# Windowed attention: each block of x read once into a ring of eleven, three transposes a tile

### What does this kernel compute?

```python
xw  = windows of _gn(x): 7 rows x 11 columns, so N = 77 tokens; 512 windows, C = 192
qkv = xw @ qkv_w + qkv_b                      # 8 heads of 24
attn = softmax(q k^T / sqrt(24)); out = attn @ v
out = out @ proj_w + proj_b                   # windows put back in place
return x + out
```

### What does the change do?

- A ring `x_ring` of eleven blocks takes the place of `x_stat`, `y_blk` and the input side of `x_norm`. Each block is read once and serves the statistics, the normalising and the residual; DVE adds the output into it in place, and it is stored from there.
- Blocks 0 to 7 are loaded by window column, eight transfers each (blocks 0 to 3 half by ACT, half by SP), all others in one transfer by SP at slot 8c - 61, which waits for the store of block c - 11. ACT stores a block in one transfer at slot 8c + 24; the last block in four pieces.
- `x_norm` and `x_split` hold three steps instead of two blocks.
- The low part of channels 128 to 191 stands beside their high part in one chunk (B_BOTH), so a tile has three chunks and three transposes. A fourth plane of `xT` (B_ONE) has ones in its lower half, written once, and in the upper half a copy by POOL of the high rows of B_BOTH. The weights are split to match: the products and their count stay.
- SP loads the small weights before its part of x. DVE normalises block 0 step by step, between the splits.
- Statistics: three a slot for the second half of an image, from later slots on; the sums, deviations and squares of an image come a slot later, squares and second moments in one slot. `v_all` has three buffers instead of four.

```diff
@@
-STAT_PIECES = [(0, 6), (6, 5)]
+RING, STEP_BUFS = 11, 3
+LOAD_LEAD = 8 * RING - 27
@@ def stat_groups(slot)
-                at = first + n // 2 if g > 1 else (h * GROUPS + n) // 5 - 3
+                at = base - 47 + n // 2 if h == 0 else base - 31 + n // 3
+                if g == 1:
+                    at = (h * GROUPS + n) // 5 - 3
...
-M1, DEV, SQ, DEV2, M2, ROOT, NEWTON, RSTD = 21, 20, 19, 18, 17, 16, 15, 14
+M1, DEV, SQ, DEV2, M2, ROOT, NEWTON, RSTD = 20, 19, 18, 18, 17, 16, 15, 14
@@ helpers
+        def column(c, w):
+            return x_ring[ROWS * w:ROWS * (w + 1), c % RING, :, :].rearrange("p c d -> p (c d)")
+        def whole(c):
+            return x_ring[:, c % RING, :, :].rearrange("p c d -> p (c d)")
+        def ring_step(s):
+            t0, n = STEP_TILES[s % PAIRS]
+            return x_ring[:, s // PAIRS % RING, t0:t0 + n, :]
@@ SP, start
             sp.wait_ge(pool_const, 2)
...
+            for row in (CB, CB + ROW_G):
+                sp.dma_start(bias_in[row:row + 1, :], b_row).then_inc(dma_rows, 16)
...
+            for c in range(BLOCKS_IMG):
+                for w in range(NWC // 2, NWC):
+                    load_x(c, w)
+            sp.wait_ge(dma_x[2], landed(2))
+            for c in range(BLOCKS_IMG, 2 * BLOCKS_IMG):
+                for w in range(NWC):
+                    load_x(c, w)
@@ SP, loop (the y_blk and x_stat loads go)
+                c, r = divmod(i + LOAD_LEAD, PAIRS)
+                if r == 0 and 2 * BLOCKS_IMG <= c < BLOCKS:
+                    reach(sp, dma_out[c % RING], 16 * (c // RING))
+                    sp.dma_start(whole(c), x_blk[c, :, :, :]).then_inc(dma_x[c % RING], 16)
@@ POOL, loop
+                    if n == PAIRS:
+                        pool.wait_ge(dve_x0, PAIRS)
...
-                    nc.gpsimd.tensor_tensor(x4, x4, of_group(mean_all, g, tiles), ALU.subtract).then_inc(pool_centred, 1)
+                    nc.gpsimd.tensor_tensor(x4, raw, of_group(mean_all, g, tiles), ALU.subtract).then_inc(pool_centred, 1)
...
-                    nc.gpsimd.tensor_copy(xs[:, :, HI2:LO], xs[:, :, CA:CH])
-                    nc.gpsimd.tensor_tensor(xs[:, :, LO:ONE], x_step(x_norm, x_s), xs[:, :, 0:CH], ALU.subtract)\
-                        .then_inc(pool_x, 1)
+                    minus(xs[:, :, CH:LO_A], xn[:, :, CA:CH], xs[:, :, CA:CH])
+                    minus(xs[:, :, LO_A:], xn[:, :, 0:CA], xs[:, :, 0:CA]).then_inc(pool_x, 1)
+                x_s = i - 1 + X_LEAD
+                if exists(x_s):
+                    pool.wait_ge(act_xT, x_s + 1)
+                    t0, n = STEP_TILES[x_s % PAIRS]
+                    by_tile = xT[parity(x_s)][0:CB, :, 0:COLS].rearrange("p k (v c r) -> p k v c r", v=WINS, c=WIN_W)
+                    nc.gpsimd.tensor_copy(by_tile[:, B_ONE, :, t0:t0 + n, :], by_tile[:, B_BOTH, :, t0:t0 + n, :]).then_inc(pool_xT, 1)
@@ ACT, start and loop
+            for c in range(BLOCKS_IMG):
+                for w in range(NWC // 2):
+                    nc.scalar.dma_start(column(c, w), x_blk[c, w, :, :]).then_inc(dma_x[c % RING], 16)
...
+                c, r = divmod(i - P_LAG - PAIRS, PAIRS)
+                if r == 0 and 0 <= c < BLOCKS - 1:
+                    act.wait_ge(dve_out, PAIRS * (c + 1))
+                    nc.scalar.dma_start(out_blk[c, :, :, :], whole(c)).then_inc(dma_out[c % RING], 16)
@@ DVE
-                last = nc.vector.bn_stats(stat6[g % 2][:, h, n, :], x_stat[h][:, :, GCH * n:GCH * (n + 1)])
+                a, b = sorted((one % RING, two % RING))
+                last = nc.vector.bn_stats(stat6[g % 2][:, h, n, :], x_ring[:, a:b + 1:b - a, :, GCH * n:GCH * (n + 1)])
...
+            normalise(0)
+            normalise(1)
             for step in range(2, PAIRS):
-                split_rest(step)
+                split_low(step - 2)
+                normalise(step)
+            split_low(PAIRS - 2)
+            split_low(PAIRS - 1)
@@ PE, loop
                     reach(pe, act_xT, min(v // PAIRS * PAIRS + PAIRS, N_PAIRS))
+                    reach(pe, pool_xT, min(v // PAIRS * PAIRS + PAIRS, N_PAIRS))
...
-                        for chunk in range(4):
-                            at = (4 * c + chunk) * PART
+                        for chunk in range(3):
+                            at = (3 * c + chunk) * PART
```

More of the change, by code:

```diff
@@ L62 @@
 LOG_SHIFT = math.log(64.0)
-A_HI, B_HI2, A_LO, B_LO1 = range(4)
+A_HI, B_BOTH, A_LO, B_ONE = range(4)
 STAT = 512 - 4 * GROUPS
-HI2, LO, ONE = CH, CH + CB, 2 * CH + CB
+LO_A = CH + CB
 def exists(index, limit=N_PAIRS):
@@ L76, in stat_groups @@
         base = g * PAIRS_IMG
-        for h, first in ((0, base - 53), (1, base - 37)):
+        for h in range(2):
             for n in range(GROUPS):
-                at = first + n // 2 if g > 1 else (h * GROUPS + n) // 5 - 3
+                at = base - 47 + n // 2 if h == 0 else base - 31 + n // 3
+                if g == 1:
+                    at = (h * GROUPS + n) // 5 - 3
                 if at == slot:
@@ L120, in window_attention @@
         exp_scale, out_scale, exp_shift = sb("exp_scale", [128, 1]), sb("out_scale", [128, 1]), sb("exp_shift", [128, 1])
-        x_stat = [sb(f"x_stat{h}", [PART, HALF, CH]) for h in range(2)]
         stat6 = [sb(f"stat6_{p}", [PART, 2, GROUPS, 6]) for p in range(2)]
@@ L127, in window_attention @@
         st_dev, st_sq = sb("st_dev", [PART, 2, GROUPS, 2]), sb("st_sq", [PART, 2, GROUPS, 2])
-        x_norm = [sb(f"x_norm{p}", [PART, TILES, CH]) for p in range(2)]
-        x_split = [sb(f"x_split{p}", [PART, TILES, 4 * CA], F16) for p in range(2)]
-        y_blk = [sb(f"y_blk{p}", [PART, TILES, CH]) for p in range(2)]
+        x_ring = sb("x_ring", [PART, RING, TILES, CH])
+        x_norm = [sb(f"x_norm{p}", [PART, 2, CH]) for p in range(STEP_BUFS)]
+        x_split = [sb(f"x_split{p}", [PART, 2, 3 * CA], F16) for p in range(STEP_BUFS)]
         xT = [sb(f"xT{p}", [128, 4, COLS + PAD], F16) for p in range(2)]
@@ L172, in window_attention @@
         dma_inv_all = [sem(f"dma_inv_all{p}") for p in range(INV_BUFS)]
-        dma_x = [[sem(f"dma_x{p}_{k}") for k in range(len(PIECES))] for p in range(2)]
-        dma_y = [[sem(f"dma_y{p}_{k}") for k in range(len(PIECES))] for p in range(2)]
-        dma_out = [[sem(f"dma_out{p}_{k}") for k in range(len(PIECES))] for p in range(2)]
-        dma_stat = [sem(f"dma_stat{p}") for p in range(2)]
+        dma_x = [sem(f"dma_x{p}") for p in range(RING)]
+        dma_out = [sem(f"dma_out{p}") for p in range(RING)]
+        dma_last = sem("dma_last")
         dma_w, dma_rows, dma_bias = sem("dma_w"), sem("dma_rows"), sem("dma_bias")
@@ L245, in _, with load_x @@
                 sp.dma_start(p32[ROW_G * g:ROW_G * g + HD, :, :], p_rows[g, :, :, :]).then_inc(dma_rows, 16)
-            b_row = qkv_b.rearrange("(a c) -> a c", a=1)
-            for row in (CB, CB + ROW_G):
-                sp.dma_start(bias_in[row:row + 1, :], b_row).then_inc(dma_rows, 16)
-            for h in range(2):
-                sp.wait_ge(stat_read, h + 1)
-                for n in range(2):
-                    sp.dma_start(x_stat[h][:, n * TILES:(n + 1) * TILES, :].rearrange("p c d -> p (c d)"),
-                                 x_rows[BLOCKS_IMG + 2 * h + n, :, :]).then_inc(dma_stat[h], 16)
+            sp.dma_start(bp[:, :], proj_b.rearrange("(a c) -> a c", a=1).broadcast_to([128, CH])).then_inc(dma_w, 16)
+            def load_x(c, w):
+                sp.dma_start(column(c, w), x_blk[c, w, :, :]).then_inc(dma_x[c % RING], 16)
+            for c in range(BLOCKS_IMG):
[5 more added lines that the diff above has]
+                    load_x(c, w)
             sp.wait_ge(dve_bp, 1)
@@ L305, in _ @@
                                     base=0, pattern=[[-1, 128]], channel_multiplier=1).then_inc(pool_const, 1)
-            for p in range(2):
-                nc.gpsimd.memset(x_split[p][:, :, ONE:], 1.0)
             pool.wait_ge(weights_big, 1)
@@ L318, in minus @@
                 return nc.gpsimd.tensor_tensor(out, a, b, ALU.subtract)
-            low, r96, v = slice(CB, 128), slice(CB + ROW_G, 128), slice(2 * CH, 3 * CH)
+            top, r96, v = slice(0, CB), slice(CB + ROW_G, 128), slice(2 * CH, 3 * CH)
             pool.wait_ge(act_w, 1)
@@ L401, in by_head @@
                 return w[rows, 0:2 * CH].rearrange("p (h d) -> p h d", d=HD)
-            top, low, v = slice(0, CB), slice(CB, 128), slice(2 * CH, 3 * CH)
+            low, v = slice(CB, 128), slice(2 * CH, 3 * CH)
             act.wait_ge(dve_scales, 1)
```

131 lines of the change are left out of this document (46 added, 85 removed).

### What did one profiled run look like?

The page is one execution under the profiler, slowest core; times in us unless marked ns, Lnnn a source line. Parts: engine busy times, 40 slices in busy tenths (PEclk is TensorE's granted clock), DMA queues, the critical chain, the costliest instruction groups (busy, mean ns, idle before and its releaser), DMA issues.

```text
span 1529.9 us, 84594 instructions
## 1 busy us (share of the span) xinstructions
PE 1361.8 (89%) x36832; PEld 1210.0 (79%) x36832; DVE 1047.8 (68%) x2227; ACT 1025.4 (67%) x1912; POOL 977.4 (64%) x1532
## 2 busy tenths in 40 slices
PE   0489899999998999999999989998999989999995
PEld 0377788888887888888888878887888878888884
DVE  5677677677766766777667866777667766666662
ACT  1567677766776677776767766776667666767761
POOL 0546766677665766767667776777667576767433
PEclk9999999999999999999999999999999999999997
DMA  7233344444444444444444443544433333433333
GB/s 211 69 95 88 112 114 129 120 118 124 108 128 100 115 129 104 129 107 132 111 114 134 113 108 108 132 123 116 116 99 97 98 95 89 106 95 93 85 84 105
DMA packets 129892, 170.36 MB, mean 111 GB/s; under 512 B 46898, under 2 KB 101490, under 8 KB 128628
## 3 DMA queue, kind: packets, MB, share of 16 engines
q1 hardware_dynamic: 98292, 100.59, 26.8%
q10 hardware_dynamic: 31232, 64.35, 14.0%
HBM read 132.04 MB, written 31.54 MB: 107 GB/s over the span
## 4 chain that ended last, share of the span: by engine, by line
PE 77%; DVE 8%; issue 6%; ACT 3%; POOL 3%; DMA 2%; SPq 1%; ACTq 0%; POOLq 0%; DVEq 0%
PE ps_a L698 13%; PE ps_b L698 13%; PE ps_q L698 11%; PE ps_k L698 11%; PE ps_a L731 10%; PE ps_s L744 8%; PE ps_s L758 5%; PE ps_k L826 4%; PE ps_q L793 3%; DVE neg_max L632 2%; POOL st_root L336 2%; DVE stat L495 2%; ACT probs L469 1%; DMA bias_in<-in_qkv_b 1%; DVE st_dev L510 1%
## 5 line engine op out<-in xcount | busy, mean ns | idle before, releaser
L632 DVE TENSOR_REDUCE neg_max<-ps_s 77x16 bf16<-77x1232 f32 x256 | 369.6, 1444 | 221.9 <-PE ps_s L758 221.1
L371 POOL TENSOR_TENSOR oT_lo<-o,oT_hi 128x308 f16<-128x308 f32 x256 | 193.7, 756 | 321.1 <-ACT oT_hi L463 321.1
L469 ACT ACTIVATE probs<-ps_s,exp_shift,exp_scale 77x1232 f32<-77x1232 f32 x256 | 349.2, 1364 | 9.9 <-PE ps_s L744 9.1
L731 PE MATMUL ps_a<-probs,v_all 77*32 77x77 f32 x8192 | 200.6, 234 | 41.1 <-issue 39.8
L452 ACT ACTIVATE v_all<-ps_a 77x384 f32<-77x384 f32 x256 | 124.9, 488 | 166.5 <-PE ps_a L698 166.4
L698 PE MATMUL ps_a<-wv_hiA,xT 128*128 128x192 f16 x1024 | 218.7, 253 | 2.5 <-issue 1.8
L345 POOL TENSOR_TENSOR o<-num,inv_all 128x308 f32<-128x308 f32 x256 | 216.2, 845 | 4.7 <-DMA inv_all<-den_dram 4.7
L439 ACT ACTIVATE xT<-ps_k 128x448 f16<-128x448 f16 x347 | 209.5, 642 | 8.9 <-PE ps_k L826 8.9
L731 PEld LDWEIGHTS ps_a<-probs,v_all 77*32 77x32 f32 x8192 | 148.7, 110 | 68.8 <-issue 44.4
L698 PE MATMUL ps_b<-wp_hi,oT_hi 128*112 128x192 f16 x694 | 188.1, 271 | 13.0 <-POOL oT_lo L371 6.8
L433 ACT ACTIVATE num<-ps_a 128x308 f32<-128x308 f32 x256 | 109.3, 427 | 133.0 <-PE ps_a L731 118.6
(11 more groups left out here) (148 smaller groups left out, 3854.9 us busy)
## 6 DMA issues: line engine op xcount, KB each, us to landing
inv_all<-den_dram SPq DMA_DIRECT2D x1024, 38.5 KB
x_stat<-in_x SPq DMA_DIRECT2D x24, 504.0 KB, 6.1
x_norm<-in_x ACTq DMA_DIRECT2D x32, 336.0 KB
x_norm<-in_x ACTq DMA_DIRECT2D x64, 168.0 KB
y_blk<-in_x SPq DMA_DIRECT2D x32, 336.0 KB
y_blk<-in_x SPq DMA_DIRECT2D x64, 168.0 KB
out<-y_blk ACTq DMA_DIRECT2D x32, 336.0 KB
out<-y_blk ACTq DMA_DIRECT2D x64, 168.0 KB
```

Of the source, the lines that this page charges most:

```text
L371: nc.gpsimd.tensor_tensor(oT_tokens(oT_lo, o), by_column(o32[o % 2]), oT_tokens(oT_hi, o), ALU.subtract).then_inc(pool_oT, 1)
L469: nc.scalar.activation(probs[i % 2][:, :, :].rearrange("p g (a n) -> p g a n", a=4), scores(), ACT.Exp, bias=exp_shift[0:TOK, :], scale=ex ...
L632: nc.vector.tensor_reduce(neg_max[:, :, :, HD:HD + 1].rearrange("p a g e -> p g (a e)"), scores(), AXIS.X, ALU.max, negate=True).then_inc( ...
L731: last = mm(o, v_all[s % V_BUFS][:, HEADS * w + NG * j + g, :], probs[s % 2][:, g, at:at + TOK], start=True, stop=True, skip_group_check=True)
```

### How fast was the old version?

| | us |
|---|---|
| median of 3 runs (lowest, highest) | 1517.04 (1514.28, 1531.82) |
| the profiled execution's own time | 1531.71 |
| its span | 1529.9 |

### What was expected?

The prediction took TensorE's own work and stops, chiefly gaps from late instructions, as the bound. 1531.7 - 16.9 + 1 - 10.6 - 3 + 0 + 2 = 1504.2, minus 14.7 gave 1490 us; range 1457 to 1552.

### Did it help?

| | before | after |
|---|---|---|
| median of 4 runs, us | 1520.55 (1514.28 to 1531.82) | 1472.81 (1470.40 to 2059.94) |
| profiled execution, its span, us | 1531.71, 1529.9 | 1473.02, 1471.4 |
| mean granted clock | 0.971 | 0.983 |
| busy DVE, ACT, POOL, us | 1047.8, 1025.4, 977.4 | 1048.5, 986.1, 1027.4 |
| moved by DMA, MB; read from HBM, MB | 170.36; 132.04 | 109.74; 71.49 |

What follows compares the result with a forecast made beforehand.

Steps and rivals of the forecast that it cites:

- gaps shrink with traffic: Rival on TensorE's idle gaps: they shrink as x traffic falls, -28 us, giving 1462; chance 0.25.
- (a): TensorE's transposes, four a tile become three: 352 fewer, all on the path, -16.9 us, bounds -10 and -18.
- (f): The start: weights by 11 us, first mean at 27 instead of 38.5, block 0's normalising -6 and +6; -10.6 us.
- (h): x's DMA traffic, three reads become one: fewer bytes against larger transfers, TensorE's gaps unchanged, 0 us.
- (b): DVE's statistics ahead of q_hi in shorter slots: hidden by the transposes and attention output, 0 us.
- (d): POOL's copy of xT's rows, 0.28 to 0.38 us, and load up 0.2 us a slot: covered, 0 us.
- (e): ACT's smaller xT eviction and fewer DMA issues: ACT is not on the path, 0 us.
- (c): DVE's squares and second moments in one slot: +3.9 and -2.8, taken as +1 us, bounds -1 and +5.
- (g): Image 2's statistics load, formerly one burst at 91 us, becomes one block every eight slots: -3 us.
- gaps grow: Rival on slots after whole-block stores and loads: instructions wait for transfers, +86 us, 1576, or 1533 at half; chance 0.28.
- The end: The kernel's end: the last store has a whole block queued before it, mostly hidden by the last projections, +2 us.
- The rival with the packet rule: Rival on TensorE's instruction refills: they wait for a whole block's transfer, on average 2 us each; chance 0.28.

Runs made afterwards that it cites:

- extra_reads: The changed kernel with the dropped y_blk and x_stat reads put back as idle loads into a spare tile nobody reads; 1502.1 us, ratio 1.002.
- pieces_early: The changed kernel with each block loaded and stored in four pieces two slots apart, loads early enough to land as before; 1452.3 us, ratio 0.970.
- whole_start: The changed kernel with the first two images' blocks loaded in one 112-partition transfer each instead of eight of 14 partitions; 1473.6 us, ratio 0.984.
- pieces_burst: The changed kernel with each whole-block load and store cut into four pieces, all issued at once in the same slot; 1526.1 us, ratio 1.021.
- combo2: The changed kernel with early spread pieces, exp and q_hi moved forward, POOL's power split, whole-block start loads, image 0's ACT loads behind weights; 1402.1 us, ratio 0.940.

### Why was the prediction right in the time and wrong in its terms?

The time (1472.8 of a range 1457 to 1552) and the side came in, but by the first rival, "gaps shrink with traffic" (1462), not by the forecast (1490). That the forecast is only 17 us off is in part luck: (a) and (f) had promised 20 us too much, which hid two fifths of what (h) had left out. My own sign of being wrong came: "issue" on PE moved by 38 us, from 62 to 24, where I had allowed 20, and what is left of it lies behind the whole transfers. Point by point, in its own letters:

- **(a) transposes, -16.9: size wrong.** 10.2 us in the changed kernel, 10.6 alone, the bound of -10 in which "another engine becomes the end". I had counted every transpose as on the path because TensorE was the busiest engine. In the slots with one tile, five of eight, exp arrives last (beside q_hi where there are three statistics), and the scores' weights already waited 0.15 us; the earlier trace rows, from which I argued, show a two-tile slot.
- **(b), (d), (e): nothing, right.** POOL's copies took 301 and 379 ns against 0.28 to 0.38 forecast, TensorE waits for pool_xT only once, 2.5 us in the start. But (b) was closer than "nothing": the profile puts 101 waits of PE's weight loads down to q_hi; in 91 of them exp ended after it, or at most 0.06 us before.
- **(c) squares and moments, +1:** the small steps cost 0.35 us more an image, +2.5, within the bounds.
- **(f) start, -10.6: wrong in sign.** +2.7. The step that failed is the rate: I took x at the rate of 112-partition loads for transfers of 14. The weights landed at 18.8 us instead of 11, the first blocks at 28.0, and the first mean came at 40.95 instead of 27. From there to the first maximum it is 34.0 us, against 33.8 before, so the second half of (f), the -6 and +6, was right.
- **(g) image 2's statistics, -3:** the two slots took 7.45 and 5.86, now 5.11 and 5.11: -3.1. Right.
- **(h) x traffic, 0: the step that failed.** It gave -49 us of excess in the profiled executions (-52 with (g)), and about -29 by medians as extra_reads puts it back. In the -49 stand 37 us of gaps, where I had expected them to stay. I had balanced fewer bytes against larger transfers and called it even; bytes weighed more. The opposing term is real but smaller: 20 us (pieces_early) for the whole-block shape, where the rival "gaps grow" had 43 to 86 more. (I had called both ends part of the range; the upper end of that rival, 1576, lies outside 1552.)
- **The end, +2:** +0.9.

The rival with the packet rule: by the Trainium skill ("DMA: Bandwidth & Descriptors", "Queues, rings and completion order") an engine changes queues only after a packet, and I had let the refill wait for a whole block. Gaps behind 55 whole transfers were 20.3 us, 0.37 us each and not 2 us. By the trace of the changed kernel, 33 instruction packets begin in the midst of the 31 whole stores, so as a rule a fetch doesn't wait for the rest of a block. Its direction agrees with pieces_early; its size, as I had used it, does not.

**Open:** why before had 27 us of gaps in one slot of the block, the last. Neither pairs without bytes (4.9 us) nor bytes with pairs issued by two engines (16.2) bring them back; pairs on ACT's queue with before's bytes were not tried. That PE lacks instructions in a gap is shown by the arrival of the packets; what keeps a packet from beginning in time (the amount ahead of it, the length of the packets, or their order in the queues) is not: no run changes one of these alone.

### What carries over to other kernels?

Idle reads are not free because nobody waits for them: here 60 MB cost 15 to 29 us by stopping the busiest engine and, in one of the two runs, lowering its clock. So remove traffic first, then spread what is left in pieces over the block, each issued in time for its first reader. Removing work from the busiest engine pays only in the stages where it arrives last; read which releaser stands ahead of the next stage in each kind of slot (exp and q_hi here), and move what does not belong ahead of it. All the edits of the last kernel were worth 71 us together, half again what the change itself gave; about 29 of them came from these readings (exp and q_hi).

### What did the runs show of the hardware?

- Loads of x in transfers of 14 partitions (115.5 KB): 148 to 159 GB/s with the DMA engines 0.92 to 0.94 busy. In transfers of 112 partitions, in whole_start, 205 GB/s at a share of 0.51. By the Trainium skill ("DMA: Bandwidth & Descriptors", "Why a DMA increments its semaphore by 16 and not by 1") the engines of a transfer divide both outermost sizes, so 14 would serve the narrow one and 8 the wide one. The wide share agrees (8 of 16 is 0.50); the narrow one is a little above 14 of 16 (0.88), with transfers of two queues in it. And yet the eight move more.
- Four DMA issues in a row on ACT took 0.68, 0.67, 1.35 and 1.62 us (pieces_burst); a single one takes 0.67 us (median in after).
- TensorE's gaps of 0.4 us and more ended 1.2 to 1.85 us after an instruction packet of 16 KB had landed, 237 of 237. Such a packet took about 1 us and came every 4.6 us; those behind gaps began 6.4 us after the last (medians).
- The kernel with the most gaps varied most: before 1485 to 1532 us, combo2 1400.0 to 1402.3.
